# Gates per slot and an accumulating scatter in place of a reload and final sums

## What was changed

`r_sb` is stored to `out` at the end of the routing stage, in one transfer. The gates are turned into a table per slot, `slot_gate` [128, 46], by products with the same one-hot tables, in two 16-bit halves (`g_high`, `g_low`, scaled by 1024), at the start of the experts' block; `in_tile` and `of_tile` stay alive for that, the first in the memory of `x_sb`. Each half of a step's result is multiplied by its slots' gates on the way from PSUM to `yo` and then added to the token's row of `out` by a scatter with `compute_op=ALU.add`. A token's two additions must not overlap, so the scatters of a step wait until those of the step before have landed. `d_y`, its reload, the final sums and the four stores are gone; `out` gets 256 spare rows for empty slots. In routing the tile and row numbers become one row number (`row16`, one product for each k instead of two), PE multiplies 46 columns instead of 138, and `take` and `give` come from the result in fewer steps.

```diff
 (routing)
+                sp.dma_start(out[0:TP * NT, :].rearrange("(p t) c -> p (t c)", t=NT),
+                             r_sb[:, :, :].rearrange("p t c -> p (t c)")).then_inc(s_out, 16)
...
-                    nc.vector.tensor_tensor(of_tile[k][:, :, CT, :], of_tile[k][:, :, CK, :],
-                                            tile16[:, k * NT:(k + 1) * NT].unsqueeze(2).broadcast_to([128, NT, ST]),
-                                            ALU.mult).then_inc(hot, 1)
-                    nc.vector.tensor_scalar(of_tile[k][:, :, CP, :], of_tile[k][:, :, CK, :], cst[:, PI0:PI0 + 1], None,
-                                            ALU.mult).then_inc(hot, 1)
+                    nc.vector.tensor_tensor(of_tile[k][:, :, CI, :], of_tile[k][:, :, CK, :],
+                                            row16[:, :].unsqueeze(2).broadcast_to([128, NT, ST]), ALU.mult).then_inc(hot, 1)
...
-                for g in (g1, g2):
-                    chain(nc.vector.tensor_scalar(g[:, :], g[:, :], 1.0 / WSCALE, None, ALU.mult))
...
-                chain(nc.vector.tensor_copy(met[:, :, :], ps[:, 6, 0:3 * ST].rearrange("p (a i) -> p a i", a=3)))
-                chain(nc.vector.scalar_tensor_tensor(ans[:, :], met[:, CP, :], float(2 * NT), met[:, CT, :], ALU.mult, ALU.add))
-                chain(nc.vector.tensor_copy(row_u[:, :], ans[:, :]))
-                chain(nc.vector.tensor_scalar(take[:, :], row_u[:, :], 1, None, ALU.logical_shift_right))
-                chain(nc.vector.tensor_scalar(free[:, :], met[:, CK, :], -1.0, 1.0, ALU.mult, ALU.add))
-                chain(nc.vector.tensor_tensor(free[:, :], free[:, :], cst[:, DM0:DM0 + ST], ALU.mult))
-                chain(nc.vector.tensor_tensor(ans[:, :], ans[:, :], free[:, :], ALU.add))
-                chain(nc.vector.tensor_copy(give[:, :], ans[:, :]))
+                chain(nc.vector.tensor_copy(met[:, :], ps[:, 6, 0:ST]))
+                nc.vector.tensor_scalar(take[:, :], met[:, :], 1.0, 0.0, ALU.subtract, ALU.max)
+                chain(nc.vector.scalar_tensor_tensor(free[:, :], met[:, :], 0.0, cst[:, DM0:DM0 + ST],
+                                                     ALU.is_equal, ALU.mult))
+                chain(nc.vector.scalar_tensor_tensor(give[:, :], met[:, :], 1.0, free[:, :], ALU.subtract, ALU.add))
...
-                        last = nc.tensor.matmul(ps[:, 6, 0:3 * ST], in_tile[k][:, t, :],
-                                                of_tile[k][:, t, :, :].rearrange("p a i -> p (a i)"),
+                        last = nc.tensor.matmul(ps[:, 6, 0:ST], in_tile[k][:, t, :], of_tile[k][:, t, CI, :],
...
 (experts, PE)
+                for k in range(2):
+                    pe.wait_ge(g_cols, ONE + 2 * k + 4)
+                    for t in range(NT):
+                        last = nc.tensor.matmul(ps[:, 6, 0:2 * ST], in_tile[k][:, t, :],
+                                                of_tile[k][:, t, GH:GH + 2, :].rearrange("p a i -> p (a i)"),
...
+                last.then_inc(g_met, 1)
                 transposes(0)
                 transposes(1)
...
 (experts, DVE)
+                nc.vector.tensor_scalar(g_high[:, :, :], gates[:, :, :], GSCALE, None, ALU.mult).then_inc(g_cols, 1)
+                dve.wait_ge(g_cols, ONE + 1)
+                nc.vector.scalar_tensor_tensor(g_low[:, :, :], gates[:, :, :], GSCALE, g_high[:, :, :],
+                                               ALU.mult, ALU.subtract).then_inc(g_cols, 1)
+                dve.wait_ge(g_cols, ONE + 2)
+                for k in range(2):
+                    for at, g in enumerate((g_high, g_low)):
+                        nc.vector.tensor_tensor(of_tile[k][:, :, GH + at, :], of_tile[k][:, :, CK, :],
+                                                g[:, k, :].unsqueeze(2).broadcast_to([128, NT, ST]), ALU.mult)\
+                            .then_inc(g_cols, 1)
+                dve.wait_ge(g_met, ONE + 1)
+                nc.vector.tensor_scalar(by_slot[:, :, :], ps[:, 6, 0:2 * ST].rearrange("p (a i) -> p a i", a=2),
+                                        1.0 / (GSCALE * WSCALE), None, ALU.mult).then_inc(g_cols, 1)
+                dve.wait_ge(g_cols, ONE + 7)
+                nc.vector.tensor_tensor(slot_gate[:, :], by_slot[:, 0, :], by_slot[:, 1, :], ALU.add).then_inc(g_cols, 1)
                 rows_in(0)
                 rows_in(1)
...
-                    nc.vector.tensor_copy(yo[s % YB][:, :, :],
-                                          ps[:, 6, 0:2 * C].rearrange("p (a n) -> p a n", a=2)).then_inc(yo_done, 1)
+                    for half in range(2):
+                        at = 2 * s + half
+                        nc.vector.tensor_scalar(yo[s % YB][:, half, :], ps[:, 6, half * C:(half + 1) * C],
+                                                slot_gate[:, at:at + 1], None, ALU.mult).then_inc(yo_done, 1)
...
 (experts, POOL)
-                    pool.wait_ge(yo_done, ONE + s + 1)
+                    if s == 0:
+                        pool.wait_ge(s_out, ONE + 16)
+                    else:
+                        pool.wait_ge(s_ysc[(s - 1) % YB], 32 * ((s - 1) // YB + 1))
                     for half in range(2):
                         at = 2 * s + half
-                        nc.gpsimd.indirect_dma_start(d_y, bass.IndirectOffsetOnAxis(ap=give[:, at:at + 1], axis=0),
-                                                     yo[s % YB][:, half, :], None).then_inc(s_ysc[s % YB], 16)
+                        pool.wait_ge(yo_done, ONE + at + 1)
+                        nc.gpsimd.indirect_dma_start(out, bass.IndirectOffsetOnAxis(ap=give[:, at:at + 1], axis=0),
+                                                     yo[s % YB][:, half, :], None, compute_op=ALU.add)\
+                            .then_inc(s_ysc[s % YB], 16)
+                for u in range(YB):
+                    pool.wait_ge(s_ysc[u], 32 * ((SL - 1 - u) // YB + 1))
```

More of the change, by code:

```diff
@@ L39 @@
 DI0 = IO0 + TP
-PI0 = DI0 + 2 * NT
-DM0 = PI0 + 1
+DM0 = DI0 + NT
 HM0 = DM0 + ST
@@ L50 @@
 WSCALE = 64.0
+GSCALE = 1024.0
+SPILL = 2 * TP
 def program(nc, x, consts, wqkvb, wo, gate, wfc, bias, wproj, out):
@@ L699, in program @@
             sem("yo_done"))
-        ya_ld = [sem(f"ya_ld{i}") for i in range(NT // PT)]
         ends_in, keys_in = sem("ends_in"), sem("keys_in")
-        s_add, s_out, one_rows = sem("s_add"), sem("s_out"), sem("one_rows")
+        s_out, one_rows, g_cols, g_met = sem("s_out"), sem("one_rows"), sem("g_cols"), sem("g_met")
         HG, GW = 3, C // 3
@@ L1191, in program @@
         bridge.close()
+        g_high = sb("g_high", [128, 2, NT], f16)
+        g_low = sb("g_low", [128, 2, NT], f16)
+        by_slot = sb("by_slot", [128, 2, ST])
+        slot_gate = sb("slot_gate", [128, ST])
+        of_tile = [sb(f"of_tile{k}", [128, NT, 4, ST], f16) for k in range(2)]
+        in_tile = [x_sb[:, :, :].rearrange("p t c -> p (t c)")[:, k * NT * TP // 2:(k + 1) * NT * TP // 2].bitcast(f16)
+                   .rearrange("p (t i) -> p t i", t=NT) for k in range(2)]
         route = ctx.enter_context(ExitStack())
@@ L1400, in _ @@
                 act.wait_ge(ex_in, ONE + 1)
-                nc.scalar.activation(g2[:, :], g2[:, :], ACT.Exp).then_inc(ex_done, 1)
+                nc.scalar.activation(gates[:, 1, :], gates[:, 1, :], ACT.Exp).then_inc(ex_done, 1)
             @block.tensor
@@ L1523, in expert @@
                     return pe.value_load(owner[0:1, s:s + 1], min_val=0, max_val=E - 1)
+                for k in range(2):
[3 more added lines that the diff above has]
+                                                of_tile[k][:, t, GH:GH + 2, :].rearrange("p a i -> p (a i)"),
+                                                start=(k == 0 and t == 0), stop=(k == 1 and t == NT - 1),
+                                                skip_group_check=True)
+                last.then_inc(g_met, 1)
                 transposes(0)
@@ L1556, in _ @@
                         bias_rows(s + 2)
-                for i in range(1, NT // PT, 2):
-                    expert_rows(act, i)
             @block.vector
@@ L1584, in _ @@
                         dve.wait_ge(s_ysc[s % YB], 32 * (s // YB))
-                    nc.vector.tensor_copy(yo[s % YB][:, :, :],
-                                          ps[:, 6, 0:2 * C].rearrange("p (a n) -> p a n", a=2)).then_inc(yo_done, 1)
-                for i in range(NT // PT):
-                    dve.wait_ge(ya_ld[i], ONE + 16)
-                    for k, g in enumerate((g1, g2)):
-                        dve.wait_ge(s_add, ONE + 2 * i + k)
-                        for t in range(i * PT, (i + 1) * PT):
-                            last = nc.vector.scalar_tensor_tensor(r_sb[:, t, :], ya[t // HT][:, t % HT, k, :], g[:, t:t + 1],
-                                                                  r_sb[:, t, :], ALU.mult, ALU.add)
-                        last.then_inc(s_add, 1)
+                    for half in range(2):
+                        at = 2 * s + half
```

(24 more changed lines are left out.)

44 lines of the change are left out of this document (14 added, 30 removed).

## The computation

```python
scores = xf @ gate_w.T + gate_b            # 2048 tokens, 8 experts
top_s, top_i = jax.lax.top_k(scores, 2)
gates = jax.nn.softmax(top_s, axis=-1)
for j in range(8):
    h = gelu(xf @ w_fc[j].T + b_fc[j])     # 192 -> 768
    y = h @ w_proj[j].T + b_proj[j]        # 768 -> 192
    out = out + comb[:, j:j + 1] * y       # comb: the two gates of a token, else 0
return t + out                             # t: the residual stream
```

## The kernel as it stood

| | us |
|---|---|
| median of 3 runs | 505.19 |
| lowest, highest run | 502.3, 512.43 |
| span of the profiled execution | 509.2 |
| PE busy in it | 374.3 (73%) |
| DVE busy | 299.9 (59%) |
| POOL busy | 246.6 (48%) |
| ACT busy | 195.8 (38%) |

### Its profile

The page is one execution under the profiler, slowest core; times in us unless marked ns, Lnnn a source line. Parts: engine busy times, 40 slices in busy tenths (PEclk is TensorE's granted clock), DMA queues, the critical chain, the costliest instruction groups (busy, mean ns, idle before and its releaser), DMA issues. The chain is left out here.

```text
span 509.2 us, 20237 instructions
## 1 busy us (share of the span) xinstructions
PE 374.3 (73%) x8195; PEld 306.7 (60%) x8195; DVE 299.9 (59%) x626; ACT 195.8 (38%) x436; POOL 246.6 (48%) x323
## 2 busy tenths in 40 slices
PE   0569889555178897999944522999999999999800
PEld 0346566343166786877733411789999889999700
DVE  2646676684124566677665793366555666666617
ACT  3355656451135366577754501312222212222100
POOL 1342223994469984645515304356656665553310
PEclk9977878675566689699965555899999999999965
DMA  6012226154946259758511201111221122231063
GB/s 201 1 48 97 93 105 168 68 172 152 242 114 189 66 180 286 224 176 250 190 57 57 73 0 34 44 50 55 58 63 55 58 63 55 57 62 35 33 240 146
DMA packets 38977, 54.97 MB, mean 108 GB/s; under 512 B 13190, under 2 KB 33190, under 8 KB 38792
## 3 DMA queue, kind: packets, MB, share of 16 engines
q1 hardware_dynamic: 30826, 29.42, 19.2%
q0 software_dynamic: 7216, 21.44, 14.5%
q10 hardware_dynamic: 880, 3.34, 1.9%
HBM read 35.47 MB, written 18.71 MB: 106 GB/s over the span
## 5 line engine op out<-in xcount | busy, mean ns | idle before, releaser
L1614 POOL DMA_INDIRECT d_y<-yo,give x46 | 50.6, 1101 | 64.0 <-DVE yo L1585 57.0
L1498 PE MATMUL ps<-xs,w_up 128*128 128x256 f16 x552 | 78.6, 275 | 0.3 <-issue 0.3
L1601 POOL DMA_INDIRECT row<-d_x,take x46 | 47.0, 1022 | 38.3 <-POOLq L1230 24.6
L1498 PEld LDWEIGHTS ps<-xs,w_up 128*128 x552 | 53.8, 98 | 7.8 <-issue 0.5
L1542 ACT ACTIVATE xb<-xs 64x256 f16<-64x256 f16 x23 | 9.6, 417 | 114.5 <-DVE xs L1566 114.5
L1578 DVE TENSOR_TENSOR hl<-hw,hh 128x512 f16<-128x512 f32 x69 | 49.1, 712 | 2.4
L1585 DVE COPY yo<-ps 128x384 f32<-128x384 f32 x23 | 12.8, 558 | 57.2 <-PE ps L1517 57.2
L1517 PE MATMUL ps<-pjh,hh 128*128 x276 | 45.5, 247 | 0.8 <-DVE hl L1578 0.7
L1517 PE MATMUL ps<-pjh,hl 128*128 x276 | 45.3, 246 | 0.0
L1517 PE MATMUL ps<-pjl,hh 128*128 x276 | 45.3, 246 | 0.0
L808 POOL TENSOR_SCALAR kx<-kvt,cst 128x192 f32<-128x192 f32 x32 | 30.0, 949 | 19.8 <-PE ps L1109 13.4
(11 more groups left out here) (222 smaller groups left out, 941.0 us busy)
## 6 DMA issues: line engine op xcount, KB each, us to landing
pjs<-wproj POOLq DMA_DIRECT2D x7, 576.0 KB, 7.2
d_kv<-kvw SPq DMA_DIRECT2D x8, 384.0 KB
d_pt<-w_up SPq DMA_DIRECT2D x16, 192.0 KB, 2.4
kvt<-d_kv SPq DMA_DIRECT2D x16, 192.0 KB, 3.5
pt<-d_pt SPq DMA_DIRECT2D x16, 192.0 KB, 3.6
x_sb<-wfc POOLq DMA_DIRECT2D x8, 384.0 KB, 4.5
fcs<-wfc POOLq DMA_DIRECT2D x6, 384.0 KB, 4.7
d_q<-qw SPq DMA_DIRECT2D x8, 192.0 KB, 2.7
```

The source lines that it names most:

```text
L1498: last = nc.tensor.matmul(ps[:, NP * u + m // 2, (m % 2) * WIDE:(m % 2 + 1) * WIDE], w[k][:, m * 128:(m + 1) * 128], x, start=(k == 0), st ...
L1601: nc.gpsimd.indirect_dma_start(row[s % RB][:, half, :], None, d_x.rearrange("p t c -> (p t) c"), bass.IndirectOffsetOnAxis(ap=take[:, at:a ...
L1614: nc.gpsimd.indirect_dma_start(d_y, bass.IndirectOffsetOnAxis(ap=give[:, at:at + 1], axis=0), yo[s % YB][:, half, :], None).then_inc(s_ysc ...
```

## Timing with the edit

The edit saved 2.6% of the run time.

The changed kernel took 494.57 us (median of 4 runs, 490.14 to 499.79) against 506.41 us (502.3 to 512.43) for the kernel before beside it: ratio 0.974, interval [0.968, 0.980]. Two later series of the same kernel gave 492.49 against 507.31 (0.965 [0.960, 0.971]) and 496.47 against 510.41 (0.961 [0.954, 0.969]). Medians are over all runs, ratios leave disturbed runs out, so a ratio isn't the quotient of its medians. The kernel is faster, as forecast, but the forecast was 484.2 us: by the ratio about 13 of the 21 us came.

A forecast was written before the change was run, and what follows sets the result against it. PE alone bounds the expert loop at 6.97 us a step, then 23.7 us follow the last scatter's issue. -2.4 + 0.1 - 18.7 = -21.0 takes 509.2 to 488.2, less 4.0 to the median: 484.2 us; range 480 to 488, wider 480 to 498.

The forecast's parts named there:

- exposed gates: Rival at the experts' block start: gate work not hidden behind the gathers, at most 6.5 - 2.4 us given back; chance 0.05.
- doubled descriptors: Rival on POOL: a scatter's issue takes 2.0 us instead of 0.98, steps 7.5 us, total 498 us; chance 0.06.
- late landings: Rival at POOL's wait before each pair: landing beyond 5.67 us lengthens every step; 539 us at 8; chance 0.14.
- the one on end work that remains: Rival in the tail: the wait for all three scatter semaphores remains; already in the 4.2 us, no separate chance.
- signs of being wrong: Steps over 7 us with POOL waiting for out's landing, or a scatter's issue far over 1 us on POOL.
- Part 1, routing: End of routing on DVE and PE: one product per slot table, fewer columns and steps; -2.4 us.
- Part 2, gates per slot: Start of the expert block: 6.5 us of gate work on DVE and PE, covered by the gather; 0 us.
- Part 3, the store of r_sb: SP's 1.5 MB store around 290 us, 9.2 us at most while transfer engines are idle; 0 us.
- Part 4, halves of yo: yo copied in two gated halves on DVE, 0.8 us at most; 0 in the loop, up to +0.24 at the end.
- Part 5, the chained scatters: POOL's wait for the previous pair: landing 4.2 us, below the loop's 5.67; 0 there, +0.1 at the last pairs.
- Part 6, the tail: Last scatter's issue to the end: 4.2 us to landing plus 0.8, 5.0 in place of 23.7; -18.7 us.
- The Trainium skill's rule: An add in the transfer engines reads two sources at about half a copy's rate: landing near 3 us, total 1.2 lower.

The follow-up runs named there:

- no drain: Changed kernel with the experts' block closed without POOL's drain, the waits for all scatters kept; 493.26 us, ratio 0.969.
- halves in turn: Changed kernel with one more wait: the second scatter of a step waits for the landing of the first; 544.49 us, ratio 1.073.
- the first without drain and with the early split: Changed kernel without POOL's closing drain, and with hh and hl of step 22 ahead of yo(21) on DVE, first measurement; 488.01 us, ratio 0.963.
- plain scatters: Changed kernel with the addition left out, so scatters overwrite rows of out; waits and order kept; 497.14 us, ratio 0.980.
- no gates: Changed kernel without the four gate products, PE's second batch and slot_gate's sum; slot_gate is a constant; 498.98 us.

## Afterwards

### Why the prediction was right in direction and short in size

The measured 494.57 us lies outside my own range of 480 to 488, and inside the wider one of 480 to 498. That is luck: the wider range was there for exposed gates, doubled descriptors and late landings, of which none cost what I had priced; what filled most of it was POOL's drain, which no rival names: the one on end work that remains speaks of the semaphores' wait alone. One of my signs of being wrong came too: the scatter's issue takes far over 1 us on POOL. It didn't mean what I had set it for.

*Part 1, routing: right.* -2.45 against -2.4. PE's batch took 0.80 us where I estimated 1.1, and DVE came later and waited for nothing.

*Part 2, gates per slot: cover right, price on POOL missed.* DVE was done 5.1 us after the first gather's issue and transposes(1) waited for the gather. But "the cover is the gather" took the gather's own duration as fixed. It begins with POOL's issue, and DVE's four products ran beside that: 1.56 + 1.29 against 1.07 + 0.97 us for the first two issues, 0.8 us, which is the delay of transposes(1). Without the products it was gone. The Trainium skill ("SBUF — State Buffer", "Who interferes with whom") says that a DVE instruction with two inputs in SBUF contends with a GpSimd instruction that reads SBUF. Of GpSimd's making of descriptors it says that a probe saw no stall by such a product, and gives a reason marked as inferred. The row differs from that: beside products of 0.93 us the issues are prolonged by 0.5 and 0.3 us, less than one product. Through what they meet, no run here shows.

The stretch up to yo(0) was then 0.3 to 0.9 us slower, and the clock accounts for that. In the order of the table, the granted clock rose from 0.50 to 1.00 5.1, 6.2 and 5.7 us behind the start of transposes(1), and yo(0) came 13.49, 14.02 and 13.82 us behind it: later by half of what the rise is later, as for work that runs at half the clock until then. In before it rose after 3.8 us, and yo(0) came after 13.15. Six other runs above start the block in the same way: in three of them (no drain, halves in turn, the first without drain and with the early split) the rise came after 4.2 to 4.5 us and yo(0) after 13.1 to 13.2, in the others after 5.3 to 5.5 and 13.6 to 13.7. So this is no fixed price of the change. The gates' matmuls didn't raise the clock, as I had assumed; why the rise comes at different times stays open.

*Part 3, the store of r_sb: right.* The first scatter (327.41 in the profile of after) is released by yo on DVE, not by SP's store.

*Part 4, halves of yo: right in the loop, 1.4 us short at the end.* The pair takes 0.74 us, inside my bound of 0.8, and PE never waits for it in the loop. In the last step I allowed 0.24. The pause of PE there grew by 0.18 (0.92 instead of 0.74), inside that. What I hadn't priced is what came behind it: the granted clock fell, and ten matmul pairs followed each other at 0.32 instead of 0.165 us (475.05 to 475.37, where before it was 479.83 to 480.00), 1.55 us more; small gaps in that down-projection before, 0.4 in all, are gone, and 0.18 + 1.55 - 0.4 = 1.3 comes near the 1.4. In the kernel before, after pauses of 0.74 and 0.73, no pair was slower than 0.34; with hl ready first, and one pause of 1.31, none either. All six profiles with pauses of 0.92 and 0.73 there (three of after, no drain, plain scatters, no gates) show the fall. But the halves in turn, where PE had worked with pauses in the steps before too, had 0.92 and 0.79 in this place, and the clock stayed at 1.00 there:

```profile
511.37 0.34 PE L1498 MATMUL ps<-pjh,hh 128*128 x2 [0.79 <-DVE hl L1581]
```

Its yo(22) follows yo(21) by 5.3 us. So the longer pauses go with the fall, but alone they don't decide it; a run that changes only the pause wasn't made, and the cause stays open.

*Part 5, the chained scatters: right in the loop, with two prices off in opposite directions.* The landing came 3.4 to 4.2 us after the issue in the second series' profile, 3.7 in the median, instead of 4.2. The issue took 1.8 us in the mean instead of the 0.98 that I took, the rival "descriptors cost POOL double" nearly to the full. It didn't add 12 us because the wait that it would have lengthened held nothing up in the loop: I had put a landing 5.2 after issue behind an issue of 2.0; it was 3.7, counted from the issue's start. What is left of that rival is POOL with half a microsecond free in two steps. In the tail it costs 0.9 us: the second half follows the first after 1.86 instead of 1.27, and the first follows yo(22) later by 0.34, 1.18 instead of 0.84. With plain scatters it is 1.20, so that isn't the addition. The trace has POOL's added wait there as an instruction of its own, over at 479.51, and the scatter begins 0.7 us behind it, where before it began 0.3 us behind yo's end.

The Trainium skill's rule ("Collectives: The Full Stack", "The bandwidth ceiling: the fold count and why AG ≠ RS ≠ AR"), which I had set beside my estimate, makes the landing near 3 us and 0.64 us per scatter on each transfer engine. That sum was loose: the 2.34 us of a plain landing hold one copy already, so the rule would give 2.7 us, an estimate by that page. The landing lies between the rule and my estimate. For the engines the measurement decides against both the rule and a copy: 40 scatters in 140 us raised the share by 0.20, 0.7 us each on top of the 0.32, about 1.0; the window of the last pair says the same, 0.38 x 5 / 2 = 0.95. That is three times a copy, not two, worked out from shares of busy time. It cost nothing here, since the share stays at 0.41.

*Part 6, the tail: the step that failed.* It was sized from the wrong instruction. I took the 0.8 us that follow the landing of SP's last store in the kernel before, and put them behind POOL's last scatter. But POOL has closing work of its own. In before its record had ended at 494.08, 15 us ahead of the end, and nothing of it shows in the last 0.8 us. With POOL last, 4.71 us of it lie open. In after, 3.4 to landing and 5.2 behind it are 8.6, against 4.2 + 0.8; the gain was 15.0, not 18.7. Without the drain it is 4.0 in all, which shows this term.

Together: the tail missed 3.7, the last step 1.4, the last pair 0.8, the gathers 0.7 to 0.9, the stretch up to yo(0) 0.3 to 0.9: 6.9 to 7.7, and 21.0 less 13.4 to 14.0 is 7.0 to 7.6. The median lay 10.4 above the forecast; 1.2 of the rest is the kernel before, which took 506.41 beside it and not 505.19, and what remains, about 2 us, is less than the scatter of the stretch ahead of the first table; where it lies isn't shown.

### What to carry to other kernels

When the end of a kernel is removed, ask what every engine still has to do after its last instruction, not only what followed the last instruction of before: closing work of an engine that used to finish early is invisible until that engine is last. A wait on landings in an in-order issuing engine is free only while that engine's own work between the two points is longer than the landing; put the two numbers beside each other, with the issue cost as it will be, and check the last pair, where that work is missing. If whole runs scatter by more than the effect, measure from an instruction behind the scatter to the end.

### What the runs showed of the hardware that I had not expected

- POOL's drain at the end of a block that issued indexed transfers took 4.71 us after accumulating scatters had landed and 7.57 after plain ones. In the kernel before its record of 10.05 us begins ahead of the last two scatters, so it isn't to be compared.
- An accumulating scatter of 128 rows of 768 bytes: 1.55 to 2.1 us to issue on POOL against 0.96 to 1.51 plain (means 1.78 and 1.10), 3.4 to 4.2 us from issue to landing against 2.34, and about 1.0 us on each transfer engine against 0.32, worked out from the shares above.
- DVE products of 128x736 f16 beside POOL's issue of gathers: 1.56 and 1.29 us instead of 1.07 and 0.97.
- The granted clock fell to 0.50 of full speed (1.2 GHz) for 3.4 us in the last down-projection, after 157 us at 1.00, behind two pauses of 0.92 and 0.73 us; behind 0.92 and 0.79 us in the halves in turn it didn't.
